# Causal mask of a maxima pass moved from a second matmul into 43 contraction rows

**Trace summary.** The page is one execution under the profiler, slowest core; times in us unless marked ns, Lnnn a source line. Parts: engine busy times, 40 slices in busy tenths (PEclk is TensorE's granted clock), DMA queues, the critical chain, the costliest instruction groups (busy, mean ns, idle before and its releaser), DMA issues.

```text
span 3828.3 us, 73316 instructions
## 1 busy us (share of the span) xinstructions
PE 3382.8 (88%) x21685; PEld 2007.1 (52%) x21956; DVE 2631.0 (69%) x7331; ACT 1676.1 (44%) x3059; POOL 1253.4 (33%) x2324
## 2 busy tenths in 40 slices
PE   6889999899998998989989899998999989998887
PEld 4454555455554555545555455554555545555454
DVE  5685767757677576675777767777667676777664
ACT  2435344354443543435435444344443444443534
POOL 3224332343223432234323342233422334232333
PEclk8899999999999999999999999999999999999999
DMA  2110000100101001010010100101001010010000
GB/s 58 20 26 12 20 17 8 36 2 20 24 2 36 2 20 24 2 37 2 20 24 2 37 2 21 24 6 32 5 18 23 17 21 16 6 20 17 18 20 4
DMA packets 56729, 68.74 MB, mean 18 GB/s; under 512 B 7497, under 2 KB 52817, under 8 KB 54673
## 3 DMA queue, kind: packets, MB, share of 16 engines
q1 hardware_dynamic: 54384, 62.11, 8.0%
q10 hardware_dynamic: 1920, 1.57, 0.1%
HBM read 9.13 MB, written 4.19 MB: 3 GB/s over the span
## 4 chain that ended last, share of the span: by engine, by line
PE 61%; DVE 23%; issue 7%; ACT 4%; POOL 3%; ACTq 1%; DVEq 0%; DMA 0%; POOLq 0%; SPq 0%; another core or an unknown queue 0%
PE bank L725 7%; PE bank L719 7%; PE bank L821 7%; DVE nmax L1363 6%; PE bank L737 6%; PE bank L605 5%; PE bank L615 5%; PE bank L807 5%; PE bank L767 4%; PE bank L563 2%; PE bank L769 2%; DVE XN L1142 2%; DVE work L1304 1%; DVE XR L1142 1%; DVE stats L1118 1%
## 5 line engine op out<-in xcount | busy, mean ns | idle before, releaser
L1363 DVE TENSOR_REDUCE nmax<-bank 128x1 f32<-128x512 f32 (+3 forms) x1408 | 848.3, 637 | 285.6 <-PE bank L769 265.6
L974 ACT ACTIVATE work<-bank 128x512 f32<-128x512 f32 x1280 | 731.5, 598 | 523.9 <-PE bank L807 392.2
L1086 POOL TENSOR_SCALAR_AFFINE_SELECT work<-work 128x256 f32<-128x256 f32 (+1 forms) x1280 | 471.4, 371 | 1094.1 <-ACT work L974 1084.9
L1051 POOL TENSOR_TENSOR work<-work 128x512 f32<-128x512 f32 x384 | 494.8, 1291 | 771.0 <-DVE work L1304 635.2
L767 PE MATMUL bank<-Ks,Qs 128*128 128x128 bf16 (+3 forms) x1954 | 503.5, 304 | 77.4 <-DVE nmax L1363 62.3
L807 PE MATMUL bank<-Qs,Ks 128*128 128x128 bf16 (+3 forms) x1936 | 434.2, 302 | 55.1 <-DVE nmax L1363 41.1
L1304 DVE SCALAR_TENSOR_TENSOR work<-work,bank 128x512 f32<-128x512 f32 x384 | 262.9, 685 | 303.4 <-PE bank L725 272.3
L737 PEld LDWEIGHTS bank<-w,work 128*128 128x128 f32 x3072 | 391.9, 193 | 131.2 <-issue 102.5
L719 PE MATMUL bank<-xT,w 128*128 128x512 f32 x768 | 420.0, 629 | 29.7 <-ACT work L933 27.9
L725 PE MATMUL bank<-xT,w 128*128 128x512 f32 x768 | 408.6, 614 | 42.4 <-DVE work L1304 42.2
L930 ACT ACTIVATE work<-bank 128x512 f32<-128x512 f32 x384 | 227.9, 593 | 486.2 <-PE bank L719 486.2
(11 more groups left out here) (153 smaller groups left out, 4225.7 us busy)
## 6 DMA issues: line engine op xcount, KB each, us to landing
Qs<-Qs SPq DMA_DIRECT2D x64, 288.0 KB
Qs<-q_part SPq DMA_DIRECT2D x96, 128.0 KB
Ks<-k_part SPq DMA_DIRECT2D x288, 32.0 KB
Qs<-Qs SPq DMA_DIRECT2D x64, 96.0 KB
Xin<-in_x SPq DMA_DIRECT2D x16, 256.0 KB, 4.7
out_x<-X SPq DMA_DIRECT2D x16, 256.0 KB, 2.3
w<-in_w SPq DMA_DIRECT2D x3, 768.0 KB, 6.2
Qs<-nmaxT ACTq DMA_DIRECT2D x128, 12.0 KB
```

The source lines that it names most:

```text
L974: A(E[s][:, m % RING, :], bank[:, ring_bank(("t", (g, u)), s), :], ACT.Exp, scale=float(HD) ** -0.5).then_inc(e_ready[s].sem, 1)
L1051: G.tensor_tensor(gT[s][:, u % GR, :], upT[s][:, u % 2, :], h1T[s][:, u % 2, :], ALU.mult)\
L1086: G.affine_select(out=v, in_=v, compare_op=ALU.is_ge, fill=0.0, base=0, pattern=pat, channel_multiplier=-1).then_inc(e_masked[s].sem, 1)
L1363: V_.tensor_reduce(nmax[s][:, g % 2, heads[0]:heads[0] + c, t], src, AX_X, ALU.max, negate=True).then_inc(mx_used[s].sem, 1)
```

**Timings so far.**

| what | before |
|---|---|
| device time, median of 3 (lowest to highest) | 3848.12 us (3835.88 to 3848.33) |
| the profiled execution's own time | 3829.99 us |
| its span | 3828.3 us |
| TensorE matmul busy | 3382.8 us, 88% |
| VectorE busy | 2631.0 us, 69% |
| ScalarE busy | 1676.1 us, 44% |
| GpSimd busy | 1253.4 us, 33% |
| chain that ended last | TensorE 61%, VectorE 23%, issue 7%, ScalarE 4%, GpSimd 3% |
| mask matmuls of the maxima pass (L769) | 2048, records of 222 ns, 397.7 us in all |
| score matmuls of the maxima pass (L767) | 2048, records of 304 ns on the mean |
| row maxima on VectorE (L1363) | 1408, 637 ns each, 848.3 us in all |
| granted TensorE clock, mean of the span | 0.969 |

**Computes.**

```python
q = (x @ wq).reshape(B, S, 16, 8).transpose(0, 2, 1, 3)     # 16 query heads of 8
k = (x @ wk).reshape(B, S, 4, 8).transpose(0, 2, 1, 3)      # 4 key heads, repeated 4 times
v = (x @ wv).reshape(B, S, 4, 8).transpose(0, 2, 1, 3)
q = q * cos + _rotate_half(q) * sin
k = k * cos + _rotate_half(k) * sin
scores = jnp.einsum('bhqd,bhkd->bhqk', q, k) / jnp.sqrt(8.0)
scores = jnp.where(causal, scores, -jnp.inf)
attn = jax.nn.softmax(scores, axis=-1)
out = jnp.einsum('bhqk,bhkd->bhqd', attn, v)
```

**Patch.** Rows 72 to 127 of `Qs` and `Kd` now hold fixed marks whose products add up to zero on and below the diagonal of a block and to a large negative number above it. `Kd` is a new copy of the stacked keys with these marks; `Ks` holds zeros there, and ones from row 75 up as the second pass wants zero effect or the maximum. The maxima pass makes the full blocks with `Ks` and the diagonal block with `Kd`, so that the mask's matmul falls away. The copy from `Ks` to `Kd` is two more transfers in `pre`, behind a wait for all nine stacked key parts. GpSimd builds the marks in `set_up` and spreads them over `Qs`, `Kd` and `Ks`. The weights of the merge and the counts of filling matmuls are other numbers.

```diff
-    MAXROW = 96
+    MAXROW = ROWS
+    MARK = MAXROW + PART
+    STEP, STRONG = 48, 30
+    CLEAR = MARK + -(-P // 3)
...
-    NSTACK = PART * PART + PART
-    NREST = PART - 1
+    NSTACK = PART + 1
+    NREST = PART
...
-    WARM = dict(ffn=(1, 3, 0), attn0=(0, 2, 0), linear=(0, 2, 0), moe=(1, 0, 0), pre=(0, 0, 0), out=(0,), heads=(3, 3))
+    WARM = dict(ffn=(0, 4, 2), attn0=(2, 0, 0), linear=(4, 3, 1), moe=(0, 0, 0), pre=(1, 2, 0), out=(0,), heads=(1, 0))
...
-            walked = [0.0, -16][:len(ahead)]
+            walked = [0.0, -12][:len(ahead)]
...
-                sp.dma_start(Qs[s][MAXROW:MAXROW + PART, :, :], Qs[s][MAXROW + PART:MAXROW + 2 * PART, :, :])\
+                sp.dma_start(Qs[s][MAXROW:MAXROW + PART, :, :], Qs[s][CLEAR:CLEAR + PART, :, :])\
                     .then_inc(stacked[s].sem, 16)
...
-                        sp.dma_start(Ks[s][r:r + HD, :, :], k_part[s][:, a, :]).then_inc(stacked[s].sem, 16)
+                        sp.dma_start(Ks[s][r:r + HD, :, :], k_part[s][:, a, :]).then_inc(k_stacked[s].sem, 16)
...
                 blocks(slice(0, REP), stacked)
+                sp.wait_ge(k_stacked[s].sem, k_stacked[s].at(n, PART * PART * 16))
+                sp.dma_start(Kd[s][0:ROWS, 0:1, :], Ks[s][0:ROWS, 0:1, :]).then_inc(stacked[s].sem, 16)
+                sp.dma_start(Kd[s][0:ROWS, 1:, :], Ks[s][0:ROWS, 1:, :]).then_inc(rest_stacked[s].sem, 16)
                 blocks(slice(REP, H), rest_stacked)
...
-                        mm(bank[:, b, c * w:(c + 1) * w], Qs[s][:, g * REP + j, t * P:w], Ks[s][:, g, 0:w],
-                           start=True, stop=True)
-                        i = mm(bank[:, b, c * w + t * P:(c + 1) * w], identb[:, :], causalb[:, :],
-                               start=False, stop=True, skip_group_check=True)
+                        q = Qs[s][:, g * REP + j, t * P:w]
+                        if t:
+                            mm(bank[:, b, c * w:c * w + t * P], q, Ks[s][:, g, 0:t * P], start=True, stop=True)
+                        i = mm(bank[:, b, c * w + t * P:(c + 1) * w], q, Kd[s][:, g, t * P:w], start=True, stop=True)
...
+            def marks():
+                def fill(v, power, sign, limit):
+                    own(G.affine_select(out=v[:, :], in_=v[:, :], compare_op=ALU.is_ge, fill=sign * 2.0 ** power,
+                                        base=3 * MARK - limit, pattern=[[1, P]], channel_multiplier=-3))
+                own(G.memset(q_mark[:, :], 0.0))
+                own(G.memset(k_mark[:, :], 0.0))
+                own(G.memset(ones_rows[:, :], 0.0))
+                for i in (2, 1, 0):
+                    fill(q_mark, STRONG - STEP * i, 1.0, i + 1)
+                    fill(k_mark, STEP * (i - 1), -1.0, i + 1)
+                fill(q_mark, STRONG + STEP, 1.0, 0)
...
+                for dst, mark, n in ((Qs, q_mark, H * T), (Kd, k_mark, KV * T), (Ks, ones_rows, KV * T)):
+                    for stream in range(2):
+                        v = dst[stream][64:P, :, :].rearrange("p h (t q) -> p (h t) q", t=T)
+                        own(G.tensor_copy(v, mark[64:P, :].unsqueeze(1).to_broadcast([P - 64, n, P])))
...
-                    own(G.memset(Qs[stream][64:P, :, :], 0.0))
-                    own(G.memset(Ks[stream][64:MAXROW, :, :], 0.0))
-                    own(G.memset(Ks[stream][MAXROW:P, :, :], 1.0))
+                marks()
```

More of the change, by code:

```diff
@@ L84, in macaron_kernel @@
     ROWS = PART * PART * HD
-    MAXROW = 96
-    assert ROWS <= MAXROW
+    MAXROW = ROWS
+    MARK = MAXROW + PART
+    STEP, STRONG = 48, 30
+    CLEAR = MARK + -(-P // 3)
+    assert CLEAR + PART <= P and STRONG + 2 * STEP <= 126
     TURNS = B // 2
     assert D == P and T == 4 and HD == 8 and REP == 4 and CH == 3 and B % 2 == 0 and TURNS >= 3
-    NSTACK = PART * PART + PART
-    NREST = PART - 1
+    NSTACK = PART + 1
+    NREST = PART
     QROWS = PART * HD
@@ L105, in macaron_kernel @@
     FRONT_W = [3.5, 3.82, 3]
[L106 to L109, removed]
+    FFN_W = [3.5, 3.82, 3] + [1.38] * 8 + [1.49, 0.49, 2.49, 1.38, 1.38, 0.65, 1.38, 1.1, 1.38, 1.79, 3.19, 2.08]
+    ATTN0_W = [3.5, 3.82, 3, 3.4, 3.31, 0.8, 1.39, 3.31, 5.82, 5.23]
+    MOE_W = [3.96, 3.1, 3.78, 4.13, 3.24, 2.99, 0.83, 1.3, 1.77] + [1.3] * 4 + [0.47, 2.13] + [1.3] * 6 + [0.8, 1.3, 0.55, 2.55] + [1.3] * 5 + [0.44, 2.16, 1.3, 1.3]
+    LINEAR_W = [3.5, 3.82, 2.76, 1.32, 0.73, 1.7, 2.27]
     FRONT, FFN, ATTN0, MOE, LINEAR = len(FRONT_W), len(FFN_W), len(ATTN0_W), len(MOE_W), len(LINEAR_W)
-    PRE_W = [1.76, 3.72, 2.25, 1.88, 0.52, 0.52, 1.84, 0.75, 0.75]
+    PRE_W = [0.16, 4.77, 0.52, 1.71, 2.97, 0.52, 1.84, 0.75, 0.81]
     PRE = len(PRE_W)
@@ L296, in macaron_kernel @@
         Ks = pair("Ks", [P, KV, S], BF16)
+        Kd = pair("Kd", [P, KV, S], BF16)
+        q_mark = sb("q_mark", [P, P])
+        k_mark = sb("k_mark", [P, P])
+        ones_rows = sb("ones_rows", [P, P])
         zeros = sb("zeros", [P, 1, S], BF16)
@@ L368, in macaron_kernel @@
         q_stacked = rises("q_stacked", PART * 16)
+        k_stacked = rises("k_stacked", PART * PART * 16)
         stacked = rises("stacked", NSTACK * 16)
@@ L997, in wait @@
                 pool.nop(nofuse=True)
+            def marks():
[9 more added lines that the diff above has]
+                fill(q_mark, STRONG + STEP, 1.0, 0)
+                own(G.affine_select(out=k_mark[:, :], in_=k_mark[:, :], compare_op=ALU.is_ge, fill=0.0,
+                                    base=3 * MARK, pattern=[[1, P]], channel_multiplier=-3))
+                own(G.affine_select(out=q_mark[:, :], in_=q_mark[:, :], compare_op=ALU.is_ge, fill=0.0,
+                                    base=CLEAR - 1, pattern=[[0, P]], channel_multiplier=-1))
+                own(G.affine_select(out=ones_rows[:, :], in_=ones_rows[:, :], compare_op=ALU.is_ge, fill=1.0,
+                                    base=-MARK, pattern=[[0, P]], channel_multiplier=1))
+                for dst, mark, n in ((Qs, q_mark, H * T), (Kd, k_mark, KV * T), (Ks, ones_rows, KV * T)):
+                    for stream in range(2):
+                        v = dst[stream][64:P, :, :].rearrange("p h (t q) -> p (h t) q", t=T)
+                        own(G.tensor_copy(v, mark[64:P, :].unsqueeze(1).to_broadcast([P - 64, n, P])))
             def set_up():
```

**Outcome.** The edit saved 1.0% of the run time.

The changed kernel takes 3803.1 us, the median of four runs (3799.65 to 3806.99), where the kernel before took 3845.99 us beside it (four runs, 3835.88 to 3848.33). The ratio is 0.990, with a 95% interval of 0.9879 to 0.9921: about 38 to 43 us less.

The account below looks back on a forecast made before the run. It took TensorE, running almost without a gap in the maxima pass, as the bound, with some waits for VectorE's row maxima. 3848 - 70 + 19 + 5 gave about 3802 us, range 3755 to 3846 us.

Parts of the forecast that it names:

- The price of a column: Maxima pass on TensorE: 128 columns off each of 2048 head blocks, 0.05 to 0.055 us each, 102 to 113 us.
- How much of it reaches the end: Maxima pass: part of the freed TensorE time becomes waits for VectorE's row maxima; two thirds, 70 us, is gained.
- the 64 added fillers: Changed filling matmuls, 64 more in all: a few microseconds, 5 us together with the hop from Ks to Kd.
- The set-up: Start, on GpSimd: copies for fills add 0 to 35 us, taken as 15, plus 4 for thirteen fills and selects.
- The second copy of the keys: Hop from Ks to Kd: in the other stream's shadow except at the first turn; 5 us together with the fillers.
- The slow case: Copies cost 35 us, maxima eat two thirds, merge order opens 25 us of waits: near 3875 us; chance of slower 0.11.

**Why the prediction was right in the sum and wrong in its terms.**

The prediction said 3802 us and the kernel takes 3803.1 us, but several steps behind it did not hold; that their errors cancelled is luck.

**The main cause.** The kernel got faster because 128 columns per head block left TensorE while a new merge order and new places of the fillers let that count. Leaving the mask's matmul out under the new order took the ratio from 0.9984 to 0.9862, 47 us; the marked rows that replace it cost 15 us of this, and the new order by itself gave 6 us: 47 + 6 - 15 = 38 us, the measured 0.990. Each of the two halves alone is worth next to nothing: the marked rows with the old order came out at 1.000, the new order with the old mask at 0.9984. That columns and order together make the gain is shown by these runs; by which waits the order does it is only in part known.

**The price of a column.** The prediction read 0.05 to 0.055 us for 128 columns from one start to the next, and 102 to 113 us in all. That was close: the trace after shows 0.16 us for 384 columns and 0.06 us for the diagonal's 128, and with no mask TensorE was busy 89 us less under the same order.

**How much of it reaches the end.** Two thirds, 70 us, was a guess from 62.3 us of waits for row maxima, and it was too much. Under the old order the removal gave 18 to 20 us, under the new one 47 us. The waits of the old trace say how often TensorE already waited, not how close VectorE was behind it. With the columns gone and the old order kept, the row maxima on the chain of waits went from 6.3% of the span to 8.2%, 241 to 313 us; VectorE's maxima take 636 ns each and had not become shorter. With the new order in both kernels they went from 218 to 261 us. The prediction also left out the clock: under the old order the median granted clock fell from 0.966 to 0.960 as the columns went, and in the kernel before 0.001 of clock goes with some 3 us (0.972 with 3824.73 us, 0.962 with 3854.40), which makes an estimate of 18 us; under the new order it stayed at 0.9635. How the rest divides between the row maxima and the clock is not shown.

**The new order.** The prediction gave the merge weights nothing and charged the 64 added fillers a few microseconds. This was the step that failed most. On the marked rows the order took the ratio from 1.000 to 0.990, 38 us. The weights and the offset brought about 14 us of it, with TensorE's wait for VectorE in the expert stage at 22 us in place of 46. The new fillers brought about 25 us, although there are more of them. About half of that goes with the clock: with the old fillers its median was 0.955, with the new ones 0.960, and two runs at 0.959, one of each kernel, lie 12.5 us apart (3819.47 and 3806.99 us). The other half may be their places: with six ahead of each maxima pass, such a six lay on the chain of waits nine times in 32 passes, 1.29 us each, 11.6 us in all; now one stands there. The 224 fillers that other places gained on balance stand before waits for normalised rows. But fillers hold more of the changed kernel's chain (31.8 us) than with the old fillers (21.8 us), and no place was tried by itself, so the cause of the 25 us stays open.

**The set-up.** The prediction put 19 us on the start, from a range of 0 to 35 us for copies in place of fills. The start grew by 6.1 us. That it is added whole was right: the first scores came 6.5 us later. The size was off because the upper price was read from a cast of 128 elements in 0.29 us, which is mostly its fixed part: a copy of 8192 elements took half of 14.15 us, 7.07 us or 0.86 ns each, so 128 of them are 0.11 us. The fill took 6.95 us. So the copies added 0.9 us where 15 were put, and the thirteen small fills and selects about 5 where 4 were put. The Trainium skill, in "GPSIMD Engine Reference", section 3.1, puts light per-element work (k up to 2 there) at 1.03 cycles per element; at the 1.2 GHz that the page gives, an estimate for 8192 elements is 7.0 us, and the trace agrees with 7.07 us.

**The second copy of the keys.** The prediction hid it in the other stream's shadow, at a cost counted within 5 us. All of the price of the marked rows was 15 to 18 us, of which 6 to 7 us is the start. So the rest, 8 to 12 us, is larger than was allowed, though the intervals are as wide as that. It is not shown to be the copy: the runs do not say which wait holds it, and the granted clock, 0.0035 lower with the marked rows under either order, would by the estimate above be about 10 us.

**Why the sum fitted.** The terms forecast were -70, +19 and +5 us, together -46. Measured were -47 for the columns under the new order, -6 for the order, and +15 for the marked rows with their longer start, together -38 us by the ratios (-43 by the medians). The gain of the columns was put 23 us too high, the start 13 us too high, the rest of the marked rows' price some 4 us too low, and the order's part was missing. (The slow case, put near 3875 us, adds up to about 3881 us by its own terms.)

**What to carry to other kernels.**

Where two streams are merged in a fixed order, a saving on one engine is worth what the order lets through: measure it with the order left alone and with the order set anew, or the first result (here 1.000) hides a change that is worth 1%. Before trusting a wait total, see what stands second on the path: what leaves it as TensorE's time can come back as the next engine's. Filling matmuls are not free either: six of them ahead of a pass were 1.29 us of the path each time that they stood on it. And compare the granted clock over all runs, not in one profile: with the old and the new fillers the profiles said 0.958 and 0.959, the medians of all runs 0.955 and 0.960.

**What the hardware showed that was not expected.**

A VectorE instruction stood still while GpSimd copied. The timeline of VectorE in the changed kernel, at the start:

```profile
14.67 0.19 DVE L1208 TENSOR_TENSOR hot<-hot 128x32 f32<-128x32 f32 x1
14.89 6.89 DVE L1226 SCALAR_TENSOR_TENSOR wroute<-hot,score 128x32 f32<-128x32 f32 x1
21.82 1.13 DVE L1241 SCALAR_TENSOR_TENSOR X<-bank,wroute,Xin 128x128 f32<-128x128 f32 x4
```

The same instruction on 128x32 elements took 0.19 us in the kernel before, where GpSimd was filling `Qs` from no source; so did one like it in the middle of that fill (7.90 to 14.85 us):

```profile
13.17 0.19 DVE L1162 SCALAR_TENSOR_TENSOR score<-hot,score 128x32 f32<-128x32 f32 x1
14.74 0.19 DVE L1188 SCALAR_TENSOR_TENSOR wroute<-hot,score 128x32 f32<-128x32 f32 x1
```

Here it is booked as busy for 6.89 us, up to the end of the first of the two copies into `Qs` (14.73 + 7.07 = 21.80 us). TensorE then waited 3.70 us for VectorE in the first stage, which ended about 5 us later. With the marked rows and the order of before, the instruction started just ahead of the same copy and was not held:

```profile
14.66 0.19 DVE L1226 SCALAR_TENSOR_TENSOR wroute<-hot,score 128x32 f32<-128x32 f32 x1
```

The copy started at 14.72 us there, and the next stage's roots came at 46.55 us against 46.58. So the hold cost nothing, since that stage waited for GpSimd's set-up anyway. The Trainium skill, in "SBUF — State Buffer", section "Who interferes with whom", says that a VectorE instruction with two inputs in SBUF contends with a GpSimd instruction that reads SBUF, and not with one that only writes it. The traces agree with both halves: 6.89 us beside the copy, 0.19 us beside the fill.
